# Early tokens in two pairs, the condition loaded on its own, and two tiny loads that touch later pieces

### What does this kernel compute?

```python
mod = (_silu(L0_c) @ L0_wmod).reshape(2, 6, 1, -1)
sa, ca, ga, sb, cb, gb = (mod[:, n] for n in range(6))
# gates ga, gb: magnitude at least 0.25, sign kept
h = _layernorm(x, axis=-1) * (1 + ca) + sa
# attention on h:
q_c = rmsnorm(h @ w_qa, g_qa);  q = q_c @ w_qb           # 192 -> 32 heads x (128 + 64)
kv = h @ w_kva;  k_c = rmsnorm(kv[..., :64], g_kva);  k_rope = kv[..., 64:]
k_nope, v = split(k_c @ w_kvb)
# rope on q_rope and k_rope, softmax over 512 keys, weighted values
x = x + ga * (attn @ w_o)
h = _layernorm(x, axis=-1) * (1 + cb) + sb
x = x + gb * (h @ W.T + bias + lora_out)
```

### What does the change do?

- Condition and gains were one load, small_in (71 words per partition), first on SyncE's queue. Now the condition is c_in (4 words per partition), first on ScalarE's queue, and the gains follow the first latent piece on SyncE's.
- x_own is first on SyncE's queue. x_rest is loaded in two parts: the tile that makes the first pair with x_own, then the other two. Both are behind the condition and the two tiny loads.
- Two tiny loads read 16 words of each of the eight modulation pieces and 16 words of four rows of the latent weights into first_words, which nothing reads.
- Statistics, root, normalising, turning and modulating go by pairs of tiles. In each pair ScalarE normalises one tile and VectorE the other. The first of VectorE's sums stands ahead of the second pair's normalising.
- The turned tokens lie in PSUM by pair, two chunks to a bank; the latent matmuls wait for the pairs in turn.
- A dummy square root follows the exponential on ScalarE. The five late loads count on one semaphore.

```diff
@@ loads on SyncE's queue
-            sp.dma_start(small_in[:, :], small).then_inc(ld_small, 16)
-            sp.dma_start(x_own[:, :], x).then_inc(ld_own, 16)
+            sp.dma_start(x_own[:, :], x).then_inc(ld_pair[0], 16)
             for c in range(HC):
...
+                if c == 0:
+                    sp.dma_start(small_in[:, :], small).then_inc(ld_small, 16)
@@ TensorE
-            def turn_tokens(c):
-                for t in range(KT):
-                    last = turn(turn_bank[c][:, t * P:(t + 1) * P], xn[:, t, c * P:(c + 1) * P], ident[:, :])
-                last.then_inc(turned, 1)
+            def turn_tokens(pair):
+                for n, (c, k) in enumerate((c, k) for c in range(HC) for k in range(2)):
+                    token = 2 * pair + k
+                    last = turn(turned_part(pair, c)[:, k * P:(k + 1) * P], xn[:, token, c * P:(c + 1) * P], ident[:, :])
+                    if n % 4 == 3:
+                        last.then_inc(turned, 1)
...
-            pe.wait_ge(xn_act, 2)
-            pe.wait_ge(xn_dve, 2)
-            for c in range(HC):
-                turn_tokens(c)
+            for pair in range(2):
+                pe.wait_ge(xn_act, pair + 1)
+                pe.wait_ge(xn_dve, pair + 1)
+                turn_tokens(pair)
...
             for c in range(HC):
                 pe.wait_ge(ld_lat[max(0, c - 1)], 16)
-                pe.wait_ge(h_ready, c + 1)
+                pe.wait_ge(h_ready, 2 * c + 1)
                 last = mm(q_lat_bank[:, 0:QR], h_t[:, c, 0:P], w_l[:, c, 0:QR], start=(c == 0), stop=(c == HC - 1))
...
+                key_latents(c, 0)
...
+                key_latents(c, 1)
+                pe.wait_ge(h_ready, 2 * c + 2 if c < HC - 1 else 2 * HC + 1)
+                key_latents(c, 2)
+                key_latents(c, 3)
@@ VectorE
-            dve.wait_ge(ld_others, 16)
-            for t in range(1, KT):
-                v.bn_stats(stats[:, t, :], tokens(t))
-            dve.wait_ge(ld_own, 16)
-            link(v.bn_stats(stats[:, 0, :], tokens(0)))
...
+            dve.wait_ge(ld_pair[0], 32)
+            v.bn_stats(stats[:, 0, :], tokens(0))
+            link(v.bn_stats(stats[:, 1, :], tokens(1)))
+            aggregate(0)
+            normalise_tokens(0)
+            dve.wait_ge(ld_pair[1], 16)
+            v.bn_stats(stats[:, 2, :], tokens(2))
+            link(v.bn_stats(stats[:, 3, :], tokens(3)))
+            aggregate(1)
             dve.wait_ge(silu_rows, 1)
...
+            sum_modulation(0, 0)
+            normalise_tokens(1)
+            sum_modulation(0, 1)
+            for c in range(1, HC):
+                for place in range(2):
+                    sum_modulation(c, place)
@@ ScalarE
-            a.dma_start(x_rest[:, :, :], x_others).then_inc(ld_others, 16)
-            act.wait_ge(ld_small, 16)
+            a.dma_start(c_in[:, :], cond).then_inc(ld_cond, 16)
+            a.dma_start(first_words[:, 0:2 * HC, :].rearrange("a (p c) w -> a p c w", p=2), w_mod_a[:, :, 0:1, 0:16].rearrange("p c a w -> a p c w")).then_inc(touched, 16)
+            a.dma_start(first_words[:, 2 * HC:, :], w_lat[0:P:P // 4, 0:1, 0:16].rearrange("p a w -> a p w")).then_inc(touched, 16)
+            a.dma_start(x_rest[:, 0, :], x_others[:, 0, :]).then_inc(ld_pair[0], 16)
+            a.dma_start(x_rest[:, 1:3, :], x_others[:, 1:3, :]).then_inc(ld_pair[1], 16)
+            act.wait_ge(ld_cond, 16)
             a.activation(e_col[:, :], c_in[:, :], ACT.Exp, scale=-1.0).then_inc(e_ready, 1)
...
+            act.wait_ge(ones_ready, 2)
+            a.activation(table[:, :], eps_ln[:, :], ACT.Sqrt)
+            for pair in range(2):
+                both, n = slice(2 * pair, 2 * pair + 2), 2 * pair
+                act.wait_ge(var_ready, pair + 1)
+                a.activation(sd[:, both], mv[:, both, 1], ACT.Sqrt, bias=eps_ln[:, :]).then_inc(sd_ready, 1)
+                act.wait_ge(shift_ready, pair + 1)
+                a.activation(xn[:, n, :], tokens(n), ACT.Identity, scale=rs[:, n:n + 1], bias=shift[:, n:n + 1]).then_inc(xn_act, 1)
...
             for c in range(HC):
...
+                if c < HC - 1:
+                    modulate(c, 0, slice(0, 2 * P))
+                else:
+                    modulate(c, 0, slice(0, P))
+                    modulate(c, 0, slice(P, 2 * P))
+                modulate(c, 1, slice(0, 2 * P))
```

More of the change, by code:

```diff
@@ L52, with build @@
 SUMMED_IN = {GATE_A: (3, 4, 5, 6), SHIFT_B: (10, 11, 11, 12), GATE_B: (15, 15, 18, 18), SCALE_B: (23, 26, 30, NH)}
-def build(nc, x, x_others, small, w_lat, wq_pack, rope_pack, wv_pack, wo_pack, w_mod, w_mod_a,
+def build(nc, x, x_others, cond, small, w_lat, wq_pack, rope_pack, wv_pack, wo_pack, w_mod, w_mod_a,
           lora_a, lora_b, lora_w, w_ffn, bias, rope_k, out):
@@ L76, in build @@
         ropek = rope_tab[:, 0:KT * RD].rearrange("p (a t d) -> p a t d", a=2, t=KT)
-        small_in = sb("small_in", [P, HC + 3 + KVR])
-        c_in, gq, gk_col, gk = small_in[:, 0:HC], small_in[:, HC:HC + 2], small_in[:, HC + 2:HC + 3], small_in[:, HC + 3:]
+        c_in = sb("c_in", [P, HC])
+        small_in = sb("small_in", [P, 3 + KVR])
+        gq, gk_col, gk = small_in[:, 0:2], small_in[:, 2:3], small_in[:, 3:]
         bias_b = sb("bias_b", [P, H])
+        first_words = sb("first_words", [1, 2 * HC + 4, 16])
         e_col = sb("e_col", [P, HC])
@@ L168, in build @@
         kv_bank, kt_bank = ps[6:8], ps[0:2]
-        ld_small, ident_ready, ld_rope, ld_bias, ld_lora, ld_ffn, stored = (
-            sem(n) for n in ("ld_small", "ident_ready", "ld_rope", "ld_bias", "ld_lora", "ld_ffn", "stored"))
+        ld_small, ident_ready, ld_rope, ld_late, stored = (
+            sem(n) for n in ("ld_small", "ident_ready", "ld_rope", "ld_late", "stored"))
         ld_lat = [sem(f"ld_lat{n}") for n in range(HC - 1)]
-        ld_own, ld_others = sem("ld_own"), sem("ld_others")
+        ld_pair, ld_cond = [sem("ld_pair0"), sem("ld_pair1")], sem("ld_cond")
         ld_mod = [[sem(f"ld_mod{s}_{k}") for k in range(HC)] for s in range(SECTIONS)]
@@ L215, in build @@
         ffn_done, y_ready = sem("ffn_done"), sem("y_ready")
+        touched = sem("touched")
         block = ctx.enter_context(nc.Block())
@@ L224, in tokens, with turned_part @@
             return x_own[:, :] if t == 0 else x_rest[:, t - 1, :]
+        def turned_part(pair, c):
+            return turn_bank[2 * pair + c // 2][:, c % 2 * 2 * P:(c % 2 + 1) * 2 * P]
         def group_in(g):
@@ L345, in _ @@
                 if g == 5:
[L346 to L350, removed]
+                    sp.dma_start(bias_b[:, :], bias.partition_broadcast(P)).then_inc(ld_late, 16)
+                    sp.dma_start(lora_a_sb[:, :, :], lora_a).then_inc(ld_late, 16)
+                    sp.dma_start(lora_b_sb[:, :], lora_b).then_inc(ld_late, 16)
+                    sp.dma_start(lora_w_sb[:, :], lora_w).then_inc(ld_late, 16)
+                    sp.dma_start(w_ffn_sb[:, :, :], w_ffn).then_inc(ld_late, 16)
             for k, cols in enumerate(PIECES):
@@ L353, in _ @@
                 sp.dma_start(out[:, cols], y[:, cols]).then_inc(stored, 16)
+            sp.wait_ge(touched, 32)
             sp.wait_ge(stored, 16 * len(PIECES))
@@ L456, in _, with key_latents @@
             keep_warm(KEEP_WARM_EARLY)
-            pe.wait_ge(xn_act, 2)
-            pe.wait_ge(xn_dve, 2)
-            for c in range(HC):
-                turn_tokens(c)
+            for pair in range(2):
+                pe.wait_ge(xn_act, pair + 1)
+                pe.wait_ge(xn_dve, pair + 1)
+                turn_tokens(pair)
+            def key_latents(c, n):
+                last = mm(kv_bank[n // 2][:, n % 2 * P:(n % 2 + 1) * P], h_t[:, c, n * P:(n + 1) * P], w_l[:, c, QR:LAT],
+                          start=(c == 0 and n % 2 == 0), stop=(c == HC - 1 and n % 2 == 1))
+                if c == HC - 1 and n % 2:
+                    last.then_inc(kv_done, 1)
             for c in range(HC):
                 pe.wait_ge(ld_lat[max(0, c - 1)], 16)
-                pe.wait_ge(h_ready, c + 1)
+                pe.wait_ge(h_ready, 2 * c + 1)
                 last = mm(q_lat_bank[:, 0:QR], h_t[:, c, 0:P], w_l[:, c, 0:QR], start=(c == 0), stop=(c == HC - 1))
@@ L467, in _ @@
                     last.then_inc(q_lat_done, 1)
+                key_latents(c, 0)
                 if c == HC - 1:
[L469 to L474, removed]
+                    pe.wait_ge(h_ready, 2 * HC)
+                key_latents(c, 1)
+                pe.wait_ge(h_ready, 2 * c + 2 if c < HC - 1 else 2 * HC + 1)
+                key_latents(c, 2)
+                key_latents(c, 3)
             pe.wait_ge(q_tok_ready, 2)
@@ L658, in _ @@
             keep_warm(KEEP_WARM - 1, q_bank)
-            pe.wait_ge(ld_lora, 48)
+            pe.wait_ge(ld_late, 16 * 5)
             for c in range(HC):
@@ L669, in _ @@
                     if k == 0 and c == 0:
-                        pe.wait_ge(ld_ffn, 16)
+                        pe.wait_ge(ld_late, 16 * 5)
```

(47 more changed lines are left out.)

### What did one profiled run look like?

How to read it: one execution, slowest core, us unless ns; L and a number is a source line. 1 busy time by engine, 2 the same in 40 slices (tenths; PEclk the granted TensorE clock), 3 DMA queues, 4 the chain that set the end, 5 groups by cost and what they waited for, 6 DMA issues and landing times.

```text
span 150.7 us, 2597 instructions; the slowest of 8 cores (147.5 to 150.7 us)
## 1 busy us (share of the span) xinstructions
PE 134.3 (89%) x833; PEld 113.7 (75%) x833; DVE 120.1 (80%) x266; ACT 98.4 (65%) x224; POOL 89.9 (60%) x94
## 2 busy tenths in 40 slices
PE   0049999899998897999899999999999979999993
PEld 0029998788886585888688987888878858879993
DVE  0088927659899999999997998999999996786612
ACT  3034538877976598787768677876899596851310
POOL 1000058835874767747766756766798899994300
PEclk9999999999999999999999999999999999999999
DMA  3999994489899990262659203953986620000002
GB/s 79 218 311 308 337 332 155 173 197 301 258 290 327 383 312 30 83 265 51 230 178 361 94 2 39 349 239 135 309 295 207 254 63 0 0 0 0 0 4 70
DMA packets 10237, 27.27 MB, mean 181 GB/s; under 512 B 1392, under 2 KB 2160, under 8 KB 9072
## 3 DMA queue, kind: packets, MB, share of 16 engines
q1 hardware_dynamic: 10080, 26.32, 53.8%
q10 hardware_dynamic: 144, 0.79, 1.9%
HBM read 26.84 MB, written 0.26 MB: 180 GB/s over the span
## 4 chain that ended last, share of the span: by engine, by line
PE 47%; DVE 29%; ACT 10%; issue 7%; DMA 5%; ACTq 0%; DVEq 0%
DVE neg_max L874 6%; PE ps L535 5%; DMA small_in<-in_small 5%; PE ps L434 4%; DVE mod_sum L701 4%; DVE pt_lo L853 3%; PE ps L521 3%; PE ps L565 3%; PE ps L471 2%; PE ps L671 2%; PE ps L377 2%; PE ps L567 2%; PE ps L566 2%; ACT probs L1097 2%; ACT pt_hi L1077 2%
## 5 line engine op out<-in xcount | busy, mean ns | idle before, releaser
L1207 POOL TENSOR_TENSOR wo_lo<-wo_in,wo_hi 128x512 fp32r<-128x512 f32 x28 | 37.2, 1330 | 7.5 <-ACT wo_hi L1052 7.5
L1221 POOL TENSOR_TENSOR probs<-probs,row_rec 128x512 f32<-128x512 f32 x25 | 26.4, 1058 | 19.2 <-DVE row_rec L844 18.9
L1097 ACT ACTIVATE probs<-ps,neg_max 128x512 f32<-128x512 f32 x32 | 22.1, 691 | 12.6 <-DVE neg_max L874 12.6
L853 DVE TENSOR_TENSOR pt_lo<-ps,pt_hi 128x512 fp32r<-128x512 f32 x32 | 21.9, 684 | 2.5 <-ACT pt_hi L1077 2.1
L874 DVE TENSOR_REDUCE neg_max<-ps 128x1 f32<-128x512 f32 x32 | 21.7, 677 | 2.4 <-PE ps L511 2.4
L1077 ACT ACTIVATE pt_hi<-ps 128x512 fp32r<-128x512 f32 x32 | 19.2, 600 | 5.8 <-PE ps L521 5.5
L521 PEld LDWEIGHTS ps<-ident,probs 128*128 128x128 f32 x128 | 16.0, 140 | 4.3
L521 PE MATMUL ps<-ident,probs 128*128 128x128 f32 x128 | 19.2, 272 | 0.0
L1052 ACT ACTIVATE wo_hi<-wo_in 128x512 fp32r<-128x512 f32 x28 | 17.8, 636 | 0.1
L505 PE MATMUL ps<-kt_hi,q_hi 128*128 128x512 f32 x32 | 14.2, 445 | 0.1
L565 PE MATMUL ps<-wo_hi,v_lo 128*128 128x512 f32 x28 | 12.2, 437 | 2.3 <-issue 1.3
(11 more groups left out here) (167 smaller groups left out, 325.9 us busy)
## 6 DMA issues: line engine op xcount, KB each, us to landing
wo_in<-in_wo_pack SPq DMA_DIRECT2D x7, 1024.0 KB, 6.7
wq_in<-in_wq_pack SPq DMA_DIRECT2D x8, 512.0 KB, 8.7
wm<-in_w_mod SPq DMA_DIRECT2D x16, 256.0 KB, 5.7
wm_a<-in_w_mod_a SPq DMA_DIRECT2D x8, 256.0 KB, 7.8
rope_in<-in_rope_pack SPq DMA_DIRECT2D x8, 256.0 KB, 8.4
wv_in<-in_wv_pack SPq DMA_DIRECT2D x8, 256.0 KB, 3.5
wo_last<-in_wo_pack SPq DMA_DIRECT2D x1, 1024.0 KB, 6.1
w_ffn_sb<-in_w_ffn SPq DMA_DIRECT2D x1, 1024.0 KB, 10.1
```

The source lines that it names most:

```text
L853: v.tensor_tensor(pt_lo[:, g % 2, :, h, :], t_bank[i % 2][:, :].rearrange("p (j q) -> p j q", q=P), pt_hi[:, g % 2, :, h, :].bitcast(fp32) ...
L1097: a.activation(probs[:, i % PROBS, :], s_bank[i % 2][:, :], ACT.Exp, bias=neg_max[:, i % PROBS:i % PROBS + 1], accum_out=row_sum[:, i % PR ...
L1207: gp.tensor_tensor(wo_lo[:, m % WO_RING, :], wo_in[:, m // GH % 2, m % GH, :], wo_hi[:, m % WO_RING, :].bitcast(fp32), ALU.subtract).then_ ...
L1221: gp.tensor_tensor(probs[:, n % PROBS, :], probs[:, n % PROBS, :], row_rec[:, n % PROBS:n % PROBS + 1].broadcast_to((P, S)), ALU.mult).the ...
```

### How long did it take before?

| | us |
|---|---|
| median of 3 runs | 151.77 (151.69 to 152.63) |
| the profiled execution's own time | 152.4 |
| span of its slowest core, core 7 | 150.7 |
| spans of the 8 cores | 147.5 to 150.7 |
| PE busy | 134.3 (89%) |
| DVE busy | 120.1 (80%) |
| ACT busy | 98.4 (65%) |
| POOL busy | 89.9 (60%) |
| DMA | 27.27 MB, mean 181 GB/s |

### Faster or slower?

Change in run time: +1.4%.

The changed kernel took 154.59 us in the median of 5 runs (152.94 to 155.11) beside 151.99 us for the kernel before. The ratio is 1.0138 with a 95% interval of 1.0072 to 1.0204.

The account below looks back on a forecast made before the run. The slowest core was taken to be bound by one chain: condition inside small_in, silu, broadcast matmul, fourteen warm-up matmuls, turns. An earlier condition gave 151.8 less 1.8, 150.0 us, range 148.6 to 151.8.

Parts of the forecast that it names:

- The condition was to land 1.5 to 2.8 us earlier on the slowest core: Head of ScalarE's queue: the condition as its own 2 KB load lands 4.2 to 5.5 us after issue, instead of 6.96 us.
- What is won at the head was to arrive at the end: Whole span: core 3's small_in took 2.80 us less and its span was 147.6 against 150.7 us, so head gains last.
- The tokens were taken not to bind: Before the turns: last normalised tile ready at 14.76 us, TensorE at warm-ups until 16.01 us, so splitting tokens gains nothing itself.
- The forecast moved the warm-ups by 1.8 us: Sum of the forecast: 1.8 us taken off 151.8 us, from the condition landing earlier ahead of the fourteen fixed warm-up matmuls.
- The tiny loads were counted as nothing: ScalarE's queue: the tiny loads that touch each piece were given no cost.
- The sums of the modulation were to cap the gain at about 2 us: VectorE's last modulation sum ends at 18.96 us, TensorE's last chunk starts at 21.41 us; these sums or wq_in then bind.
- The second way to lose that the forecast named: Condition gains nothing; touching loads and later issues push the second pair about 1.5 us behind the warm-ups: 153.3 us; slower 0.08.

### Why the prediction failed: the tokens, not the condition, bound the earlier start, and TensorE lost its clock waiting for them

The forecast was 150.0 us against a measured 154.59 us, 1.4% slower than before (interval 0.7% to 2.0%). The main cause is the place of the two tiny loads. They stand ahead of the token loads on ScalarE's queue and hold it for 1.23 and 0.60 us on the slowest core, and by the time the tokens' loads are issued (3.15 and 3.64 us), SyncE has issued four more loads than at 1.24 us, when the first of them goes out without the tiny loads. The second pair of tokens lands at 12.5 to 13.7 us, and TensorE waits 1.07 to 2.00 us between the turns of the first pair and those of the second. With these two loads left out the kernel took 151.13 us beside 152.06 us for the kernel before (ratio 0.995, interval 0.992 to 0.998); with the same two loads behind the tokens it took 151.47 us (0.997, interval 0.993 to 1.000). So what they read costs nothing that shows, and their place costs some 2.9 us, an estimate from two ratios to the kernel before that come from separate measurements (1.0138 less 0.995, of 152 us).

**The condition was to land 1.5 to 2.8 us earlier on the slowest core: it landed earlier than that, and part was given away.** It landed 2.8 to 3.6 us after its issue on the eight cores, instead of 6.96 us on the slowest. But ScalarE had five loads to issue before it could load its table, until 4.1 us, and the exponential, the first use of the condition, ran at 5.3 to 5.4 us on every core, where the slowest had it at 7.79 us. Without the tiny loads it ran at 3.7 to 4.4 us. Cores that had been lucky before, with the exponential at 4.7 to 5.0 us, won nothing.

**What is won at the head was to arrive at the end: this failed.** It was read from two cores of the kernel before, 2.8 us apart in the condition's landing and 3.1 us apart in their spans. On the faster of these the tokens had come early as well (x_rest landed 5.7 us after its issue, 7.9 us on the slower), so the comparison could not tell which of the two loads mattered. With the condition put first, x_own first on SyncE's queue, and neither pairs nor tiny loads, the exponential ran at 3.7 to 4.3 us and the kernel was still 1.3% slower (interval 0.5% to 2.0%): TensorE ran out of warm-ups 1.1 to 2.4 us before the statistics of the tokens were there, and on four cores the sixteen passes behind that gap took 3.21 to 3.78 us instead of 2.05 us. The four other cores ended at 148.8 to 149.7 us, where the slowest core of the kernel before on that chip has 148.9 to 150.9 us: without the slow passes no loss shows, and no clear gain.

**The tokens were taken not to bind, as they were ready (14.76 us) before the warm-ups ended (16.01 us): a slack of 1.25 us was taken as if it were large.** The forecast moved the warm-ups by 1.8 us, more than that slack, and did not ask where the tokens would be. In the changed kernel the last tile was ready at 17.01 us on the slowest core, 2.25 us later than before.

**The tiny loads were counted as nothing: the step that cost most.** Their bytes are few, but their issue time is in series with the tokens'. The Trainium skill, in "DMA: Bandwidth & Descriptors", section "Issuing engines are not separate DMA queues", says that loads from all issuing engines end up on the same 16 DMA engines, and that the time to initiate one is usually small beside the transfer. The first half agrees with the second pair's load, which landed 9.0 to 10.1 us after its issue, and 7.9 to 9.3 us after it where the kernel without the tiny loads issued it 1.9 us earlier. The second half agrees for the token loads (0.45 us to issue, 6.5 us and more to land) and not for the tiny one: 512 bytes took 1.23 us to issue, more than a token tile of 256 KB, and there the measurement decides.

**The clock was left out of the forecast.** With gaps of 2.30 to 2.51 us between the turns, cores fell to a granted clock of 0.50 (1.2 GHz) for a little over 3 us and ended at 152.4 to 153.1 us; their neighbours in the same execution, with gaps of 1.11 to 1.93 us, stayed at 1.00 and ended at 150.7 to 151.2 us. Five more warm-up matmuls in the gap, with the tokens as late as ever, brought 154.84 us down to 153.37 us on one chip (151.83 us before), and 8 lowered cores in 16 became 1 in 32, whose clock fell elsewhere. The loss of some 3 us against the kernel before thus splits into about 1.5 us of late tokens and 1.5 us of clock. Against the changed kernel without its tiny loads the late tokens cost more: on another chip that took 151.13 us and the one with the filled gap 153.42 us, 2.3 us. Idle time is not the whole rule of the clock: on two cores sixteen passes also ran at half pace behind gaps of 1.13 and 0.69 us, where those ahead of the gap had been slow as well, and what decides it is not shown. The Trainium skill, in "TensorE: Matmul & The Clock Gate", section "What's actually happening", says that half rate is the default and activity releases it; the stretches of this case agree, with 0.50 after the idle stretch and 1.00 again from 23 us on, while TensorE was busy. Ahead of TensorE's first matmul, where it has nothing to do, the granted clock reads 1.00 and does not agree.

**The sums of the modulation were to cap the gain at about 2 us: not reached in the changed kernel.** TensorE never got far enough ahead to meet them. Without the tiny loads it did: on five of eight cores it waited 0.19 to 0.97 us for modulated chunks, and VectorE's sums ahead of these waited for their pieces. So this cap can be part of why that kernel gained only 0.9 us. The second way to lose that the forecast named, late tokens behind the warm-ups at 153.3 us, was about half of what happened; it was tied to a condition that lands no earlier, and got too little weight.

What the pairs are worth alone was not measured. With the condition early in both, the kernel with pairs and without tiny loads stood at 0.995, the one with a whole x_rest at 1.013, on another chip; they also differ in the shape of the loads. The pairs let the warm-ups go on after two tiles instead of four.

### What carries over to other kernels?

Before a start is moved forward, list every input of the stage with its landing time, and compare the smallest slack with the gain that is hoped for: the second-latest load becomes the bound. On a queue, count the time to issue each load, not its bytes; probes and touches go behind whatever the critical path loads. When keep-warm work has a fixed count, releasing it earlier opens a gap at its end. Here that cost the wait and then, on some cores, the clock, so its count has to grow with the wait.

### What did the runs show of the hardware?

- Issue time does not follow the size: on ScalarE's queue the tiny load of eight separate pieces, 0.5 KB, took 1.09 to 1.24 us, the one of four rows 0.60 us, a token load of 256 or 512 KB in rows of 2 or 4 KB 0.45 us, and the condition's 2 KB 0.41 us. Behind the token loads the two tiny ones took as long as ahead of them. The shape is not all either: on SyncE's queue of the kernel before, eight loads of one shape, the modulation pieces of 256 KB, took 0.42 to 1.62 us each on core 7. What sets the issue time is not shown.
- The granted clock does not show every slow stretch. On core 5 of the kernel with the condition alone, the longest at 152.2 us, sixteen warm-up passes behind a gap of 1.86 us took 3.78 us instead of 2.05 us, though its clock reads 1.00 in every stretch (the first of the two lines is that of the twelve passes ahead of the gap):

```profile
7.89 2.77 PE L436 MATMUL ps<-ones 128*128 128x128 f32 x12
...
12.52 3.78 PE L436 MATMUL ps<-ones 128*128 128x128 f32 x16 [1.86 <-DVE mv L716]
```

  Two stretches inside those passes, the granted clock after POOL's count:

```profile
13.00:14.00 1.00, 1.00 (x7) 1.00 (x7) 0.96 (x4) 0.69 (x1) 0.00 (x0) 1.00 0.91 262
14.00:15.00 1.00, 1.00 (x6) 1.00 (x6) 1.00 (x4) 0.83 (x2) 0.00 (x0) 1.00 0.80 261
```

  Seven and six passes in a microsecond are the pace of the stretches at 0.50. The twelve passes ahead of the gap had that pace too (0.23 us each, beside 0.13 us). So here the gap need not have lowered anything: it may be that TensorE had not reached its full pace before it. The Trainium skill, in "TensorE: Matmul & The Clock Gate", section "Seeing it yourself", warns that the records of the gate have been seen to be unreliable, and asks for a cross-check; the duration of equal matmuls was that check here.
